# Loading and cutting the weights inside the first experts' program, and the heads' output in units 0 to 5

### What is the reference?

```python
def experts(x):                      # x: 8192 tokens x 128
    scores = softmax(x @ classifier.T)                  # 32 routed + 8 zero experts
    idx = top_k(scores + bias, 6)
    w = scatter(scores[idx] * 2.5)
    out = x * w[:, 32:].sum(-1)
    for e in range(32):              # inner width 64
        gate, up = split(x @ gate_up[e].T)
        out += w[:, e] * (silu(gate) * up @ down[e].T)
    return out

x = x + 0.5 * experts(layernorm(x))
x = x + batch_attention(layernorm(x))     # 16 heads, softmax over the batch, then @ Wo.T + bo
x = x + 0.5 * experts(layernorm(x))       # the same weights again
x = x + 0.5 * dense(layernorm(x))         # hidden 384, integer weights / 127
x = x + attention(layernorm(x))
x = x + 0.5 * dense(layernorm(x))
```

### Which lines change?

The block that loaded and cut the weights is gone. A class `Opening` does its work inside the first experts' program: x's first tile is requested first, the weights' raw values land in columns of x that are filled later, and the cuts are placed between the steps of the first tile. The cuts of the projections and of the dense weights move into units 5 to 9 of the first tile, their low parts to GpSimd. In the tables of both experts' programs the copy of x moves from unit 10 to 9, and the output of the heads moves from units 2, 3, 7 and 8 to units 0, 0, 4 and 5. Ahead of the first tile, TensorE turns the first rows back before the second output projection instead of after it.

```diff
-def load_block(nc, k, ins):
...
+class Opening:
...
+    AT = (12 * TILE, 8 * TILE, 4 * TILE, 12 * TILE, 12 * TILE + PROJECTIONS * P)
...
+    def sync(self, sync, t):
+        if t == 0:
+            self.load(sync, self.WG, "wg")
+            self.load(sync, self.WU, "wu")
+            for name in self.NOW:
+                sync.dma_start(self.tensor_of(name), self.ins[name]).then_inc(self.const_loaded, 16)
+        elif t == 1:
+            self.load(sync, self.WD, "wd")
+            for name in self.LATER:
+                sync.dma_start(self.tensor_of(name), self.ins[name]).then_inc(self.later_loaded, 16)
+            sync.wait_ge(self.low_done, self.WG + 1)
+            self.load(sync, self.PROJ, "proj")
+            sync.dma_start(self.raw(self.FFN).bitcast(I32),
+                           self.ins["ffn"]).then_inc(self.loaded[self.FFN], 16)
+        elif t == 3:
+            sync.wait_ge(self.low_done, self.WD + 1)
+        elif t == 11:
+            sync.wait_ge(self.rest_done, 2)
...
+    def begin_scalar(self, act):
+        k, ins = self.k, self.ins
+        act.dma_start(k.ident[:, :], ins["ident"]).then_inc(self.ident_loaded, 16)
+        for c in range(CH):
+            act.dma_start(k.bias[:, c, :],
+                          ins["bias"].partition_broadcast(P)).then_inc(self.const_loaded, 16)
+        act.dma_start(k.bv_row[:, :], ins["bv"].partition_broadcast(P)).then_inc(self.later_loaded,
+                                                                                 16)
...
+    def high(self, act, n):
...
+        self.nc.scalar.activation(self.parts[n][0][:, :], self.raw(n),
+                                  ACT.Copy).then_inc(self.high_done, 1)
...
+    def low(self, dve, n):
+        dve.wait_ge(self.high_done, n + 1)
+        high, low = self.parts[n]
+        self.nc.vector.tensor_tensor(low[:, :], self.raw(n), high[:, :],
+                                     ALU.subtract).then_inc(self.low_done, 1)
...
+    def rest_low(self, pool, n):
+        pool.wait_ge(self.high_done, n + 1)
+        high, low = self.parts[n]
+        self.nc.gpsimd.tensor_tensor(low[:, :], self.raw(n), high[:, :],
+                                     ALU.subtract).then_inc(self.rest_done, 1)
...
-    FAR = dict(copy=10, turn=12, moments=12, aggregate=13, deviation=13, rows=15)
+    FAR = dict(copy=9, turn=12, moments=12, aggregate=13, deviation=13, rows=15)
...
-    OUTPUT = dict(o_high=2, o_low=3, o_project=7, o_add=8)
...
+    OUTPUT = dict(o_high=0, o_low=0, o_project=4, o_add=5)
...
         if self.heads is not None:
             prepare("o_high", 1, 1)
-        for s, t in (("rows", 0), ("high", 0), ("copy", 1), ("exp", 0), ("rows", 1)):
+        if self.opening is not None:
+            self.opening.high(act, Opening.WG)
+        prepare("rows", 0, 0)
+        if self.opening is not None:
+            self.opening.high(act, Opening.WU)
+        for s, t in (("high", 0), ("copy", 1), ("exp", 0)):
             prepare(s, t, t)
+        if self.opening is not None:
+            self.opening.high(act, Opening.WD)
+        prepare("rows", 1, 1)
...
+                if self.opening is not None and is_first(t):
+                    if u == 6:
+                        self.opening.high(act, Opening.PROJ)
+                    elif u == 8:
+                        self.opening.high(act, Opening.FFN)
...
+                if self.opening is not None and is_first(t):
+                    if u == 7:
+                        self.opening.rest_low(pool, Opening.PROJ)
+                    elif u == 9:
+                        self.opening.rest_low(pool, Opening.FFN)
...
+        if self.opening is not None:
+            self.opening.low(dve, Opening.WG)
+            self.opening.low(dve, Opening.WU)
+            self.opening.wait_constants(dve)
         for s, t in (("shift", 0), ("moments", 1),
...
+        if self.opening is not None:
+            self.opening.low(dve, Opening.WD)
...
-        prepare("turn", 0, 0)
+        for s in ("turn", "back"):
+            prepare(s, 0, 0)
         if self.heads is not None:
             prepare("o_project", 1, 1)
-        for s, t in (("back", 0), ("logits", 0), ("turn", 1)):
+        if self.opening is not None:
+            self.opening.wait_constants(pe)
+        for s, t in (("logits", 0), ("turn", 1)):
             prepare(s, t, t)
...
-        load_block(nc, k, ins)
-        early_stages(nc, k, "early_", ins["xT"])
+        early_stages(nc, k, "early_", ins)
```

### What does the profiler show before the change?

How to read it: one execution, slowest core, us unless ns; L and a number is a source line. 1 busy time by engine, 2 the same in 40 slices (tenths; PEclk the granted TensorE clock), 3 DMA queues, 4 the chain that set the end, 5 groups by cost and what they waited for, 6 DMA issues and landing times. The chain is left out here.

```text
span 2970.6 us, 81140 instructions
## 1 busy us (share of the span) xinstructions
PE 2724.3 (92%) x27312; PEld 2192.8 (74%) x27312; DVE 2444.5 (82%) x4163; ACT 1843.7 (62%) x3279; POOL 2167.7 (73%) x1452
## 2 busy tenths in 40 slices
PE   5999999996699999999999997799999999999998
PEld 3777777775577777777777776577777777777776
DVE  5777777779899999999999997577777777777776
ACT  4666666666466666656666664566666666666665
POOL 2666666667799999999999998466666666741156
PEclk9999999999899999999999999799999999999999
DMA  3000000006111111111111110100000000000000
GB/s 119 8 8 7 7 7 7 7 22 149 49 39 40 38 36 38 34 36 37 35 42 41 39 38 10 36 15 15 14 14 14 7 0 1 0 1 0 0 22 36
DMA packets 91331, 79.33 MB, mean 27 GB/s; under 512 B 63456, under 2 KB 72032, under 8 KB 90720
## 3 DMA queue, kind: packets, MB, share of 16 engines
q1 hardware_dynamic: 89552, 75.55, 9.4%
q10 hardware_dynamic: 1552, 0.42, 0.1%
HBM read 50.76 MB, written 25.17 MB: 26 GB/s over the span
## 5 line engine op out<-in xcount | busy, mean ns | idle before, releaser
L1647 POOL TENSOR_TENSOR heads_e<-heads_e,heads_inverse 128x2048 f32<-128x2048 f32 x256 | 1049.4, 4110 | 27.4 <-ACT heads_inverse L1611 21.6
L1621 ACT ACTIVATE heads_e<-heads_score 128x1024 f32<-128x1024 f32 x512 | 520.8, 1017 | 367.2 <-PE heads_score L1501 366.8
L1569 DVE TENSOR_REDUCE heads_top<-heads_score 128x64 fp32r<-128x1024 f32 x512 | 607.3, 1241 | 8.7 <-PE heads_score L1491 8.7
L1576 DVE TENSOR_REDUCE heads_partial<-heads_e 128x128 f32<-128x1792 f32 x256 | 521.4, 2037 | 0.3 <-ACT heads_e L1621 0.3
L776 POOL TENSOR_TENSOR late_h_low<-late_h,late_h_high 128x512 fp32r<-128x512 f32 x256 | 330.2, 1292 | 212.7 <-ACT late_h_high L677 212.7
L776 POOL TENSOR_TENSOR early_h_low<-early_h,early_h_high 128x512 fp32r<-128x512 f32 x256 | 330.7, 1292 | 209.6 <-ACT early_h_high L677 209.4
L1501 PE MATMUL heads_score<-heads_top,heads_minus 128*128 128x512 f32 x1024 | 372.0, 445 | 79.3 <-DVE heads_top L1569 75.6
L1491 PEld LDWEIGHTS heads_score<-heads_queries,heads_keys 128*128 128x128 bf16 x8192 | 255.5, 98 | 90.6 <-issue 67.5
L1491 PE MATMUL heads_score<-heads_queries,heads_keys 128*128 128x64 bf16 x8192 | 285.9, 194 | 19.5 <-DMA heads_queries<-thirds_q 19.5
L1514 PE MATMUL heads_heads<-heads_e,heads_values 128*32 128x128 f32 x8192 | 289.3, 280 | 7.6 <-POOL heads_e L1647 6.2
L847 DVE TENSOR_TENSOR late_up<-late_up,late_share 128x512 f32<-128x512 f32 x256 | 178.8, 699 | 107.7 <-PE late_up L275 98.5
(11 more groups left out here) (281 smaller groups left out, 6412.6 us busy)
## 6 DMA issues: line engine op xcount, KB each, us to landing
heads_keys<-thirds_k SPq DMA_DIRECT2D x512, 32.0 KB
heads_queries<-thirds_q SPq DMA_DIRECT2D x512, 32.0 KB
thirds_q<-early_heads_thirdsq SPq DMA_DIRECT2D x48, 128.0 KB, 2.3
thirds_k<-early_heads_thirdsk SPq DMA_DIRECT2D x48, 128.0 KB, 2.3
xT<-in_xT SPq DMA_DIRECT2D x16, 256.0 KB, 2.7
x_kept<-xT SPq DMA_DIRECT2D x16, 256.0 KB, 2.0
heads_kept<-heads_heads_out SPq DMA_DIRECT2D x256, 16.0 KB
late_heads_in<-heads_kept SPq DMA_DIRECT2D x16, 256.0 KB, 2.7
```

The costliest lines, as they stand in the source:

```text
L1569: nc.vector.tensor_reduce(top[half][:, :], score[slot][:, :].rearrange("p (b q) -> p q b", b=BATCH), AX.X, ALU.max).then_inc(top_done, 1)
L1576: nc.vector.tensor_reduce(partial[slot % 2][:, :], e[slot][:, 0:COUPLES, :, :].rearrange("p a q t -> p q a t"), AX.XY, ALU.add).then_inc(s ...
L1621: nc.scalar.activation(e[c][:, :, half * HALF:(half + 1) * HALF, :], score[slot][:, :].rearrange("p (a t q) -> p a q t", a=BATCH // 2, t=2 ...
L1647: nc.gpsimd.tensor_tensor(e[piece][:, :, :, :], e[piece][:, :, :, :], inverse[piece % 2][:, :].unsqueeze(1).unsqueeze(3).broadcast_to([P, ...
```

### How long did it take before?

| what | us |
|---|---|
| median of three runs | 2971.77 |
| profiled execution: time; span | 2972.75; 2970.6 |
| TensorE matmul busy | 2724.3 (92%) |
| VectorE busy | 2444.5 (82%) |
| GpSimd busy | 2167.7 (73%) |
| ScalarE busy | 1843.7 (62%) |
| GpSimd, low part of h, one of 256 (L776) | 1.292 |
| VectorE, product with the share, one of 256 (L847, second experts) | 0.699 |
| VectorE, product with the gate, one of 256 (L852, second experts) | 0.692 |
| ScalarE, high part of wu, 2048 columns (L252) | 1.89 |
| TensorE, first rows turned back (L389) | 1.12 |
| TensorE, starts of passes of 512 columns at 60.01 and 60.25 | 0.24 apart |

### What was predicted before the run?

TensorE was taken to set the pace in both experts' programs, with nothing of the experts running until the weights are loaded and cut. Start 19, stall -1, addition 4 and turning back 2 sum to 24 us: 2948 us, range 2938 to 2956.

### Did it help?

The kernel now needs 0.79% less time.

The changed kernel takes 2946.72 us (median of 4 runs, 2946.32 to 2949.38) against 2971.08 us (median of 4) for the kernel before. The ratio is 0.9921, 95% interval 0.9909 to 0.9932: 24.4 us or 0.8% faster. The profiled executions have spans of 2970.6 and 2944.8 us, 25.8 us apart.

What follows compares the result with a forecast made beforehand.

Steps and rivals of the forecast that it cites:

- The copy of x 19.8 us earlier: Start of the first experts: the copy of x's first tile can start near 5.5 us instead of 25.34.
- 0.8 us lost on the way to the first expert matmul: Start: wu's cut (1.89 us) stands beside the turning back (1.12), costing about 0.8 us and leaving 19 us.
- 1 us for a stall from GpSimd's two remaining cuts: GpSimd's cuts of about 2.3 and 2.9 us, against 0.8 us slack a unit and four units' lag, cost 1 us.
- 4 us from the addition in unit 5: Second experts: moving VectorE's addition from unit 8 to 5 saves 0.3 us in each of 14 tiles, 4 us.
- the routing steps of units 5 to 10 already fill VectorE's gaps: Second experts: reason for taking only 0.3 us a tile, though TensorE waited about 0.94 us a tile for the thirds.
- 2 us from the turning back ahead of the second projection: Before the second experts: the first turning back no longer stands behind the second projection, which waited 4.5 us; gain 2 us.
- Units 0 and 1 too full with the output's work: Opposing case: TensorE waits 1.7 us in each of 14 tiles, giving back 24 us, ending at 2972; same 0.03.

Runs made afterwards that it cites:

- the tables alone: Kernel before, loading block kept, with only both programs' tables and TensorE's order of the first steps changed; 2960.04 us, ratio 0.9967.
- one wait more on VectorE: Changed kernel with wg's low part formed only after GpSimd finished the shift of the first tile's normalisation; 2945.79 us in a single execution.

### Why was the prediction right?

The forecast was 2948 us (2938 to 2956), faster; measured were 2946.7 us. The main cause is the start: the first matmul with expert weights begins at 19.2 us instead of 36.9, because loading and cutting the weights no longer stands as a block ahead of the first tile. With the earlier start alone the kernel took 2953.1 us against 2970.5, 17.4 us less. The second cause is one step of one engine: VectorE's addition of the heads' output in unit 5 instead of 8 cuts TensorE's waits for the thirds (the routing weights, each cut into three bf16 parts) from 12.5 to 3.4 us and shortens the second experts by some 9 us. With the addition alone put back in unit 8 the changed kernel took 2953.2 us, and the second experts behind their first four units 611.0 us instead of 602.9.

That the forecast came within 2 us is partly luck. At the start it took 1.4 us too little for what is lost on the way and 1 us for a stall that did not come; in the second experts it had 5.3 us too little for the tiles and 0.9 too much for the first steps, and a loss of 2.4 us that it did not have made up for a part. Term by term:

- **The copy of x 19.8 us earlier: right.** It started at 5.52 us, 19.82 earlier. Having x early is not the reason. With the block kept and x requested as its first transfer, the first expert matmul moved by only 0.6 us: the copy still had to wait for the end of the block, which came 2 us later.
- **0.8 us lost on the way to the first expert matmul: too small, it was 2.2.** The forecast had only the cut of wu beside the turning back; between the start of the rows and the cut of the normalised x that cost 0.5 us. The other 1.7 came before the rows, where the forecast had no cost at all: GpSimd's negation of the means took 1.73 us instead of 0.20 while VectorE formed the low part of wg beside it. Holding VectorE back until GpSimd was done made the negation 0.20 us again, but TensorE then waited 3.18 us for constants behind the weights. The first expert matmul came at 18.76 us there, 18.1 us earlier than in the kernel before and still not 19: the order of the transfers is the next limit.
- **1 us for a stall from GpSimd's two remaining cuts: none.** GpSimd forms the low parts of the projections' and the dense weights between the units of the first tile. In the changed kernel:

```profile
50.79 2.28 POOL L310 TENSOR_TENSOR proj_low<-xT,proj_high 128x896 fp32r<-128x896 f32 x1
53.03 2.55 POOL L837 TENSOR_TENSOR early_h_low<-early_h,early_h_high 128x512 fp32r<-128x512 f32 x2
55.54 2.67 POOL L310 TENSOR_TENSOR ffn_low<-xT,ffn_high 128x1152 fp32r<-128x1152 f32 x1
```

  They delay h's low parts, but from 19 to 60 us TensorE has only three waits, none of them for GpSimd (one 2.4, one 1.3 and one 0.7 us, all for ScalarE). The lag of four units takes them in.
- **4 us from the addition in unit 5: mis-sized, it was 9.** The step that failed is "the routing steps of units 5 to 10 already fill VectorE's gaps". They did not. VectorE in a tile of the second experts before the change, from the product with the share of unit 8 on:

```profile
2141.24 0.70 DVE L847 TENSOR_TENSOR late_up<-late_up,late_share 128x512 f32<-128x512 f32 x1 [0.69 <-PE late_up L275]
...
2142.58 0.63 DVE L519 TENSOR_TENSOR late_mask<-late_marked,late_biased 128x160 f32<-128x160 f32 x1
2143.24 0.33 DVE L521 SCALAR_TENSOR_TENSOR late_route<-late_mask,late_route 128x160 f32<-128x160 f32 x1
2143.91 0.75 DVE L801 SCALAR_TENSOR_TENSOR xT<-late_bank,biases,xT 128x512 f32 x1 [0.34 <-DVE late_route L521]
...
2148.73 0.29 DVE L542 CAST late_thirds<-late_route 128x128 bf16<-128x128 f32 x1
```

  And in the changed kernel, from the addition in unit 5 on:

```profile
2116.69 0.75 DVE L869 SCALAR_TENSOR_TENSOR xT<-late_bank,biases,xT 128x512 f32 x1
2117.36 0.69 DVE L921 TENSOR_TENSOR late_up<-late_up,late_share 128x512 f32<-128x512 f32 x1
...
2121.55 0.70 DVE L921 TENSOR_TENSOR late_up<-late_up,late_share 128x512 f32<-128x512 f32 x1
...
2122.89 0.32 DVE L563 TENSOR_TENSOR late_mask<-late_marked,late_biased 128x160 f32<-128x160 f32 x1
...
2127.86 0.29 DVE L586 CAST late_thirds<-late_route 128x128 bf16<-128x128 f32 x1
```

  Before, VectorE stood idle for 0.69 us ahead of unit 8's product. Its mask step (L519, which marks the chosen experts) then took 0.63 us, beside a step of GpSimd, and 0.34 us more went by between the routing step and the addition; only behind the addition came the steps that end in the thirds. From unit 8's product to the end of the thirds that is 7.78 us (2141.24 to 2149.02). After, the addition is out of the way, unit 8's product (at 2121.55) has no idle time ahead of it, the mask step takes 0.32 us, and the same way takes 6.60 us (2121.55 to 2128.15). So what the addition cost the chain is more than its own 0.7 us: the forecast had neither the 0.34 us of idle time nor the 0.31 us by which the mask step was longer. With the addition alone put back in unit 8 both are there again (0.34 us, and a mask step of 0.50). A tile takes 38.69 us (the product of unit 6 at 2117.36 and again at 2156.05) instead of 39.31 (that of unit 7 at 2138.43 and 2177.74): 0.62 us in each of 14 tiles, 8.7 us.
- **2 us from the turning back ahead of the second projection: 1.1.** Ahead of the first tile of the second experts, TensorE now turns the first rows back before the second output projection. From the first output projection to the first gate it took 13.9 instead of 15.0 us. The 4.5 us of waiting for the second projection's low part became 4.8 us of waiting for the rows, and only the projection itself left the path.
- **Units 0 and 1 too full with the output's work, the forecast's way to no gain at all: it did not happen.** TensorE's waits for the rows in the second experts are 6.1 us in all, against 6.2 before, and no new one appears.

What the forecast did not have is a loss of 2.4 us in the first four units of the second experts (19.1 us before, 21.5 after). It does not go with the change: the other five kernels took 17.8 (the start alone), 19.3 (the tables alone), 19.4 (the addition back in unit 8), 19.3 (one wait more on VectorE) and 21.5 us (the block kept, x first) there. It goes with TensorE's clock: in the changed kernel TensorE was granted 0.50 of it, the 1.2 GHz level, for the last 14.2 us of the stretch, in the kernel before 0.83 on average for the last 11.5; the other kernel with 21.5 us was granted 0.50 too. The loss cancelled a part of what the forecast had too small.

### What carries over to other kernels?

A block that loads and prepares everything costs its whole length: in the kernel before ScalarE issued transfers until 7.25 us, VectorE then worked on the weights from 10.49 to 18.87 us without a pause, and the last cut ended at 21.5. What pays is to give the first tile only what it needs and to hang the rest on steps that have slack, and then the order of the transfers is the next limit. Work of an engine that seems full should be placed by the idle time ahead of a chain, not by the engine's average: moving one 0.7 us step from the middle of a chain to before it gave 0.6 us a tile, while moving the work that feeds it gave next to nothing by itself. Check each such move with that step alone put back.

### What did the runs show of the hardware?

VectorE and GpSimd can stop each other. A subtraction of VectorE with two inputs in SBUF stops GpSimd; in the changed kernel:

```profile
9.69 2.29 DVE L304 TENSOR_TENSOR wg_low<-xT,wg_high 128x2048 fp32r<-128x2048 f32 x1 [0.82 <-ACT wg_high L293]
10.30 1.73 POOL L398 TENSOR_TENSOR early_minus_mean<-early_mv,minus_one 128x4 f32<-128x4 f32 x1
...
15.68 2.29 DVE L304 TENSOR_TENSOR wu_low<-xT,wu_high 128x2048 fp32r<-128x2048 f32 x1 [3.70 <-ACT wu_high L293]
...
16.76 2.34 POOL L458 TENSOR_TENSOR early_low<-early_full,early_high 128x512 fp32r<-128x512 f32 x1 [4.45 <-ACT early_high L444]
```

The negation ends at 12.03 us, right behind the subtraction (11.98); the low part of x ends 1.13 us behind the next one (17.97), and took 1.26 us in the kernel before, with VectorE idle. The diagonals took 3.45 us beside the cut of wd instead of 1.47.

The other direction shows in the second experts. VectorE's mask step, with two inputs in SBUF, takes 0.32 us when GpSimd is idle. In the kernel before GpSimd was at work on the low part of h from 2141.73 to 2143.03 us, and the mask step that began at 2142.58 ended at 2143.21. In 15 of its 16 tiles the step took 0.56 to 0.63 us and ended 0.18 us behind GpSimd's; in the changed kernel, where GpSimd's had ended or was about to end when it began, it took 0.32 us in all tiles but the last. A very small step of GpSimd did not do this: the subtraction at 9.69 us above began inside one of 128x4 (1.02 us from 9.32) and took 2.29 us, as with GpSimd idle.

The Trainium skill's page "SBUF — State Buffer", section "SBUF: two separate sides", says that a VectorE operation with two SBUF inputs and a GpSimd operation that reads SBUF share a port pair, and that whichever starts first keeps it for the whole instruction. The trace agrees with 1.73 against 0.20 us where VectorE was first and with 0.63 against 0.32 us where GpSimd was, but not in the 128x4 step that left the subtraction at 2.29 us.

The moment at which TensorE becomes fast differs between executions of the same instructions. The changed kernel and the one with the addition in unit 8 are the same in the first experts. From 34 to 39 us the changed kernel was granted 0.50 of the clock, the 1.2 GHz level, with passes of 512 columns 0.43 us apart; the other was granted 1.00, the 2.4 GHz level, with passes 0.23 us apart (columns: stretch, length, busy time and count of TensorE, weight loads, VectorE, ScalarE and GpSimd, granted clock, share and GB/s of the DMA). First the changed kernel, then the other:

```profile
34.00:39.00 5.00, 5.00 (x14) 4.03 (x14) 2.04 (x4) 2.92 (x5) 3.40 (x3) 0.50 0.39 105
```

```profile
34.00:39.00 5.00, 5.00 (x27) 4.22 (x27) 2.77 (x6) 4.11 (x6) 3.70 (x3) 1.00 0.33 105
```

TensorE was busy for all five microseconds in both, after 5.00 busy microseconds of the 7 from 26 to 33 in both. The first diagonal product of the first experts came at 39.5 us in one and 36.7 in the other. Why the moments differ stays open; differences of 2 to 3 us in the first units of a program are in any case no finding about an edit; the steady tiles behind them, 602.7 to 602.9 us with the addition in unit 5 and 611.0 to 612.2 with it in unit 8, are.
